# Experts' outputs added to the residual rows in memory by accumulating indirect transfers, instead of being gathered and summed in the merging stage

## The diff under test

A row of the list `xs` now has two more elements: the gate and the token's number ahead of the 64 channels. The first copies of all rows are scattered with the first gate in place; once they have landed, VectorE overwrites the gate (between the fourth and fifth of eight table heads that it copies meanwhile), and the second copies are scattered. Slots that no row takes carry gate zero and a number in 512 spare rows behind `h1`. In the experts' stage VectorE takes gates and numbers of a block out of its input, multiplies the block's output by the gate in the operation that takes it from PSUM, and GpSimd adds the block's rows to `h1` in memory with four accumulating indirect transfers, after those of the block before have landed. The merging stage loads `h1`, normalises it in a pipeline of three groups and stores `x2` and `x2T`; the pairs' stage reads `h1` in place of `h2`.

```diff
+ROW = C + 2
...
@@ stage_route
-        rows = m.sb("rows", [CK, NCK, C])
+        rows = m.sb("rows", [CK, NCK, ROW])
+        token = m.sb("token", [CK, NCK])
+        spare = m.sb("spare", [128, SLOTS // 128 // CLEARS])
...
-                sp.dma_start(rows[:, a:b], d["x1_chunks"][:, a:b]).then_inc(rows_in, 16)
+                sp.dma_start(rows[:, a:b, ROW - C:ROW], d["x1_chunks"][:, a:b]).then_inc(rows_in, 16)
...
-            sp.wait_ge(shared, 1)
-            sp.dma_start(d["share"], share[:]).then_inc(listed, 16)
-            sp.wait_ge(placed, 1)
-            sp.dma_start(d["pos"], pos[:]).then_inc(listed, 16)
...
-        def take(eng, which, copy):
+        def take(eng, which, copy, after=None):
             for h in range(HEADS):
+                if after and h == HEADS // 2:
+                    after()
...
+            nc.vector.tensor_copy(clear[:, :, 1], spare[:]).then_inc(clear_ready, 1)
+            nc.vector.tensor_copy(rows[:, :, 1], token[:]).then_inc(named, 1)
...
-            v.sem_inc(shared, 1)
+            nc.vector.tensor_copy(rows[:, :, 0], share[:, 0]).then_inc(gated, 1)
+
+            def regate():
+                v.wait_ge(scattered, NCK * 16)
+                nc.vector.tensor_copy(rows[:, :, 0], share[:, 1]).then_inc(gated, 1)
...
-            take(v, 1, nc.vector.tensor_copy)
+            take(v, 1, nc.vector.tensor_copy, regate)
...
-            for n in range(NCK):
-                for k in range(2):
+            g.wait_ge(named, 1)
+            for k in range(2):
+                g.wait_ge(gated, k + 1)
+                for n in range(NCK):
                     g.indirect_dma_start(d["xs"], bass.IndirectOffsetOnAxis(ap=pos[:, k, n:n + 1], axis=0),
                                          rows[:, n, :], None).then_inc(scattered, 16)
...
@@ stage_experts
-                for k in range(2):
-                    sp.dma_start(xr[:, b % XB, :, k], d["xs_blocks"][b]).then_inc(x_in[b % XB], 16)
+                    sp.wait_ge(token_ready, 2 * (b - XB + 1))
+                sp.dma_start(xr[:, b % XB, :, 0:ROW], d["xs_blocks"][b]).then_inc(x_in[b % XB], 16)
+                sp.dma_start(xr[:, b % XB, :, ROW:ROW + C], d["xs_blocks"][b][:, :, ROW - C:ROW])\
+                    .then_inc(x_in[b % XB], 16)
...
+            def take_token(b):
+                v.wait_ge(x_in[b % XB], b // XB * 32 + 32)
+                if b >= MB:
+                    v.wait_ge(y_ready, b - MB + 1)
+                    v.wait_ge(stored[b % YB], b // YB * 64)
+                nc.vector.tensor_copy(gate[:, b % MB], xr[:, b % XB, :, 0]).then_inc(token_ready, 1)
+                nc.vector.tensor_copy(token[:, b % MB], xr[:, b % XB, :, 1]).then_inc(token_ready, 1)
+
             def take_y(b):
+                v.wait_ge(token_ready, 2 * b + 2)
                 v.wait_ge(y_folded, b + 1)
                 if b >= YB:
-                    v.wait_ge(stored[b % YB], b // YB * 16)
-                nc.vector.tensor_copy(yr[:, b % YB], pst[:, :, 0:C]).then_inc(y_ready, 1)
+                    v.wait_ge(stored[b % YB], b // YB * 64)
+                tt(yr[:, b % YB], pst[:, :, 0:C], gate[:, b % MB].unsqueeze(2).broadcast_to((128, 4, C)), ALU.mult)\
+                    .then_inc(y_ready, 1)
...
+                    if t == 4 and b + 1 < NSB:
+                        take_token(b + 1)
                     if t == 5 and b:
                         take_y(b - 1)
...
                 g.wait_ge(y_ready, b + 1)
-                g.dma_start(d["ys_blocks"][b], yr[:, b % YB]).then_inc(stored[b % YB], 16)
+                if b:
+                    g.wait_ge(stored[(b - 1) % YB], (b - 1) // YB * 64 + 64)
+                for c in range(4):
+                    g.indirect_dma_start(d["h1_rows"], bass.IndirectOffsetOnAxis(ap=token[:, b % MB, c:c + 1], axis=0),
+                                         yr[:, b % YB, c], None, compute_op=ALU.add).then_inc(stored[b % YB], 16)
...
@@ stage_merge (GpSimd's part and VectorE's sums and serial order go; what comes in)
+            def load(i):
+                j = i % (DEPTH + 1)
+                if i > DEPTH:
+                    sp.wait_ge(normed, (i - DEPTH) * G)
+                sp.dma_start(h[:, j], d["h1_chunks"][:, i * G:(i + 1) * G]).then_inc(h_in[j], 16)
...
+            for s in range(NG):
+                if s + DEPTH < NG:
+                    load(s + DEPTH)
+                j = s % DEPTH
+                sp.wait_ge(normed, (s + 1) * G)
+                sp.dma_start(d["x2_chunks"][:, s * G:(s + 1) * G], x2[:, j]).then_inc(stored[j], 16)
+                sp.wait_ge(xT_ready, s + 1)
+                sp.dma_start(d["x2T_flat"][:, s * G * CK:(s + 1) * G * CK],
+                             xT[:, j].rearrange("c k t -> c (k t)")).then_inc(turned_out[j], 16)
...
+            for i in range(NG + 2):
+                a, b, e = i, i - 1, i - 2
+                if group(a):
+                    v.wait_ge(h_in[a % (DEPTH + 1)], a // (DEPTH + 1) * 16 + 16)
+                if group(e):
+                    v.wait_ge(rooted, (e + 1) * norm.ROOT)
+                    if e >= DEPTH:
+                        v.wait_ge(stored[e % DEPTH], e // DEPTH * 16)
+                        v.wait_ge(x_turned, e - DEPTH + 1)
                 for k in range(norm.ROOT):
+                    if group(b):
+                        v.wait_ge(rooted, b * norm.ROOT + k)
+                        if k == 0:
+                            v.wait_ge(joined, (b + 1) * G)
+                        norm.invert(k, b % 3, rooted)
+                    c = k % G
+                    if group(a) and k < G:
+                        nc.vector.bn_stats(norm.stats[:, a % 3, c, :], h[:, a % (DEPTH + 1), c, :]).then_inc(measured, 1)
+                    if group(a) and k >= G:
+                        v.wait_ge(measured, a * G + c + 1)
+                        nc.vector.bn_aggr(norm.mv[:, a % 3, c, :], norm.stats[:, a % 3, c, :]).then_inc(joined, 1)
+                    if group(e) and k % 2:
+                        norm.scale(x2[:, e % DEPTH], h[:, e % (DEPTH + 1)], e % 3, k // 2, normed)
...
@@ stage_pairs
-                sp.dma_start(hin[:, b], d["h2"][s]).then_inc(rest_in[b], 16)
+                sp.dma_start(hin[:, b], d["h1"][s]).then_inc(rest_in[b], 16)
```

More of the change, by code:

```diff
@@ L772, in stage_route @@
     with Mem(nc, "route") as m:
+        CLEARS = NSB // 3
         router = m.sb("router", [C, E])
         x = m.sb("x", [C, NB * TOK])
-        rows = m.sb("rows", [CK, NCK, C])
+        rows = m.sb("rows", [CK, NCK, ROW])
+        token = m.sb("token", [CK, NCK])
+        spare = m.sb("spare", [128, SLOTS // 128 // CLEARS])
         order = m.sb("order", [CK, E])
@@ L783, in stage_route @@
         thin = lambda name: m.sb(name, [CK, NCK])
-        logit, rest, eq, pick, first, second, place = (wide(n) for n in (
-            "logit", "rest", "eq", "pick", "first", "second", "place"))
+        logit, rest, eq, pick, first, second = (wide(n) for n in (
+            "logit", "rest", "eq", "pick", "first", "second"))
+        place = logit
         both = wide("both")
@@ L788, in stage_route @@
         top1, top2, at, total, inv, e2, den = (thin(n) for n in ("top1", "top2", "at", "total", "inv", "e2", "den"))
-        CLEARS = 12
-        clear = m.sb("clear", [128, SLOTS * C // 128 // CLEARS])
+        clear = m.sb("clear", [128, SLOTS // 128 // CLEARS, ROW])
         share = m.sb("share", [CK, 2, NCK])
@@ L828, in stage_route @@
         consts_in, rows_in, listed = m.sem("consts_in"), m.sem("rows_in"), m.sem("listed")
-        clear_ready, cleared = m.sem("clear_ready"), m.sem("cleared")
+        clear_ready, cleared, named, gated = (m.sem(n) for n in ("clear_ready", "cleared", "named", "gated"))
         x_in = [m.sem(f"x_in{k}") for k in range(PARTS)]
-        (routed, lifted, ex_ready, masks_ready, counted, counts_ready, ranked, placed, shared, owned, dve) = (
+        (routed, lifted, ex_ready, masks_ready, counted, counts_ready, ranked, placed, owned, dve) = (
             m.sem(n) for n in ("routed", "lifted", "ex_ready", "masks_ready", "counted", "counts_ready", "ranked",
-                               "placed", "shared", "owned", "dve"))
+                               "placed", "owned", "dve"))
         scattered = m.pool_dma_sem("scattered")
@@ L855, in _ @@
                 sp.dma_start(t[:], d[n]).then_inc(consts_in, 16)
+            for t, n in ((token, "route_token"), (spare, "route_spare")):
+                sp.dma_start(t[:], d[n]).then_inc(listed, 16)
             for k in range(3):
                 a, b = k * NCK // 3, (k + 1) * NCK // 3
-                sp.dma_start(rows[:, a:b], d["x1_chunks"][:, a:b]).then_inc(rows_in, 16)
+                sp.dma_start(rows[:, a:b, ROW - C:ROW], d["x1_chunks"][:, a:b]).then_inc(rows_in, 16)
             sp.wait_ge(clear_ready, 1)
@@ L861, in _ @@
             for k in range(CLEARS):
-                sp.dma_start(slots[k], clear[:]).then_inc(cleared, 16)
```

(85 more changed lines are left out.)

## What the kernel has to compute

```python
def _L0_ffn_ref(x, router_w, w1, w2, w3):
    flat = x.reshape(-1, C)
    logits = flat @ router_w.T
    probs = jax.nn.softmax(logits, axis=-1)
    topk_probs, topk_idx = jax.lax.top_k(probs, TOP_K)
    topk_probs = topk_probs / (jnp.sum(topk_probs, axis=-1, keepdims=True) + 1e-09)
    onehot = jax.nn.one_hot(topk_idx, N_EXPERTS, dtype=flat.dtype)
    gates = jnp.einsum('nk,nke->ne', topk_probs, onehot)
    h1 = jnp.einsum('nc,ehc->neh', flat, w1)
    h3 = jnp.einsum('nc,ehc->neh', flat, w3)
    h = jax.nn.silu(h1) * h3
    y = jnp.einsum('neh,ech->nec', h, w2)
    out = jnp.einsum('ne,nec->nc', gates, y)
    return out.reshape(B, T, C)
...
h = _L0_tok_ref(x, L0_tok_W, L0_tok_b)
h = jnp.concatenate([h, txt], axis=1)
h = h + _L0_attn_ref(_layernorm(h, axis=-1), ...)
h = h + _L0_ffn_ref(_layernorm(h, axis=-1), L0_ffn_router_w, L0_ffn_w1, L0_ffn_w2, L0_ffn_w3)
h = h + _L1_attn_ref(_layernorm(h, axis=-1), ...)
h = h + _L1_ffn_ref(_layernorm(h, axis=-1), ...)
```

## Baseline

| | |
|---|---|
| median of 3 runs | 7123.63 us (7123.36 to 7132.01) |
| time of the profiled execution | 7129.62 us |
| span of the profile | 7127.8 us |
| busy share of the span | PE 87%, PEld 52%, DVE 74%, ACT 60%, POOL 38% |
| stretch of 628 to 1050 us (experts): busy | PE 411.85 us, DVE 211.50 us, POOL 29.39 us of 422 |
| stretch of 1050 to 1200 us (mostly merging): busy | PE 21.96 us, DVE 65.09 us, POOL 99.04 us of 150 |

### Its profile

How to read it: one execution, slowest core, us unless ns; L and a number is a source line. 1 busy time by engine, 2 the same in 40 slices (tenths; PEclk the granted TensorE clock), 3 DMA queues, 4 the chain that set the end, 5 groups by cost and what they waited for, 6 DMA issues and landing times.

```text
span 7127.8 us, 117034 instructions
## 1 busy us (share of the span) xinstructions
PE 6192.3 (87%) x26443; PEld 3692.7 (52%) x26443; DVE 5246.5 (74%) x19261; ACT 4279.4 (60%) x9500; POOL 2717.3 (38%) x3936
## 2 busy tenths in 40 slices
PE   6364990739999999999999999999999999999996
PEld 5252550525555555555555555555555555555554
DVE  3722544638888888888888888878888888888884
ACT  2211440426767677666767677767766676767774
POOL 0144007333434344443434343444444343434343
PEclk7566995869999999999999999999999999999996
DMA  6484433442222222222222222222222222222223
GB/s 204 99 281 121 132 113 68 99 121 56 58 54 67 73 59 59 60 72 54 64 61 68 60 60 54 61 76 62 59 59 73 54 60 61 67 65 58 56 60 77
DMA packets 457031, 563.85 MB, mean 79 GB/s; under 512 B 182995, under 2 KB 412616, under 8 KB 454243
## 3 DMA queue, kind: packets, MB, share of 16 engines
q1 hardware_dynamic: 396099, 455.12, 23.7%
q0 software_dynamic: 60192, 100.66, 5.9%
HBM read 348.01 MB, written 80.41 MB: 60 GB/s over the span
## 4 chain that ended last, share of the span: by engine, by line
PE 56%; DVE 10%; issue 7%; ACT 4%; DMA 1%; DVEq 0%; SPq 0%; ACTq 0%; POOL 0%
PE mem_ps_kv L2164 36%; PE mem_ps_z L2153 9%; DVE mem_wt L2473 4%; PE mem_ps_c L2239 3%; ACT mem_ex L2305 3%; PE mem_ps_c L2224 1%; PE mem_ps_c L2231 1%; PE mem_ps_s L2214 1%; DVE mem_mx L2529 1%; DVE mem_ps_s L2524 1%; PE mem_ps_s L2231 1%; PE mem_ps_s L2224 1%; DVE mem_ps_c L2524 1%; PE mem_ps_a L2184 1%; DVE mem_match L2617 1%
## 5 line engine op out<-in xcount | busy, mean ns | idle before, releaser
L2164 PE MATMUL mem_ps_kv<-mem_wt,mem_table 128*128 128x488 f32 x8064 | 4051.4, 584 | 202.5 <-DVE mem_wt L2473 186.1
L2305 ACT ACTIVATE mem_ex<-mem_ps_z,mem_lift 128x488 f32<-128x488 f32 x4032 | 2670.6, 665 | 902.6 <-PE mem_ps_z L2153 817.1
L2473 DVE SCALAR_TENSOR_TENSOR mem_wt<-mem_ps_z,mem_ex 128x488 f32<-128x488 f32 x4032 | 2650.4, 658 | 626.2 <-ACT mem_ex L2305 573.4
L2153 PE MATMUL mem_ps_z<-mem_Zc,mem_pick 128*128 128x488 f32 x4034 | 2725.8, 676 | 33.1 <-DVE mem_kvT L2677 18.2
L2164 PEld LDWEIGHTS mem_ps_kv<-mem_wt,mem_table 128*128 128x128 f32 x8064 | 1446.0, 189 | 1214.3 <-DVE mem_wt L2473 820.4
L2733 POOL DMA_INDIRECT mem_fetch<-lone_rows,mem_ids x1362 | 1332.1, 978 | 491.2 <-issue 418.0
L2153 PEld LDWEIGHTS mem_ps_z<-mem_Zc,mem_pick 128*128 128x128 f32 x4034 | 767.7, 190 | 668.8 <-issue 668.8
L2694 POOL TENSOR_TENSOR mem_cand<-mem_lists 122x64 f32<-122x64 f32 x635 | 131.3, 239 | 1718.1 <-DVEq L2416 1718.1
L2351 ACT ACTIVATE mem_fetch<-mem_fetch,mem_share 104x128 f32<-104x128 f32 x1376 | 543.2, 396 | 0.0
L2709 POOL TENSOR_TENSOR mem_S<-mem_S,mem_cut 122x256 f32<-122x256 f32 x127 | 77.8, 613 | 782.5 <-DVEq L2448 782.5
L2239 PEld LDWEIGHTS mem_ps_c<-mem_vv,mem_PT 91*91 91x91 f32 x3132 | 301.4, 164 | 125.7 <-issue 125.7
(11 more groups left out here) (371 smaller groups left out, 8341.2 us busy)
## 6 DMA issues: line engine op xcount, KB each, us to landing
mem_xc<-x3T_halves SPq DMA_DIRECT2D x522, 136.5 KB
mem_Zc<-mem_Zh SPq DMA_DIRECT2D x508, 122.0 KB
mem_Zc<-mem_Zl SPq DMA_DIRECT2D x508, 122.0 KB
mem_xb<-x3T_halves SPq DMA_DIRECT2D x252, 122.0 KB
moe_w<-w SPq DMA_DIRECT2D x42, 704.0 KB
mem_fetch<-lone_rows,mem_ids POOLq DMA_INDIRECT x1362
tok_patches<-in_patches SPq DMA_DIRECT2D x32, 588.0 KB, 6.9
route_raw<-in_tableT SPq DMA_DIRECT2D x8, 2048.0 KB, 14.3
```

Of the source, the lines that this page charges most:

```text
L2153: mm(ps_z[(b * NT4 + n) % RING][:, 0:BLK], pick[:, n % NT8], Zc[:, b % 2, n // NT8], start=True, stop=True).then_inc(z_done, 1)
L2164: last = mm(ps_kv[b % 2][:, 0:BLK], table[:, n], wt[:, (b * NT4 + n) % RING], start=n == 0, stop=n == NT4 - 1)
L2305: run(ex[:, k], ps_z[k][:, 0:BLK], ACT.Exp, bias=lift[:, 0:1]).then_inc(ex_ready, 1)
L2473: stt(wt[:, k], ps_z[k][:, 0:BLK], 0.0, ex[:, k], ALU.is_ge, ALU.mult).then_inc(wt_ready, 1)
```

## Expected

Stages run serially behind barriers, with merging bound by GpSimd's 156 gathers; 7124 - 127 (merging) + 8 (routing) + 7 (experts) = 7012 us. Range 6993 to 7075 us, chance of faster 0.92.

## On the chip

The kernel now needs 1.1% less time.

The changed kernel takes 7051.14 us, median of 4 runs (7046.63 to 7058.94), beside 7126.72 us before (median of 4): a ratio of 0.9894, 95% interval 0.9877 to 0.9912, so 76 us less. 112 us less were forecast; the time lies inside the stated range. The profiled execution took 7050.0 us with a span of 7048.2 us.

What follows compares the result with a forecast made beforehand.

Steps and rivals of the forecast that it cites:

- The merging term: From the experts' last copy to the last scaling: without gathers, weighted sums and store, 209 to 82 us, -127 us.
- The wait ahead of the first group: Merging stage: some 12 us before the groups, 8.0 us from copy to first gather plus 3.9 us for three more issues.
- The 13 groups: Merging stage: statistics, root and scaling, 5.4 us a group even run serially, about 70 us for 13 groups.
- Routing: Scatter, paced by GpSimd at 1.285 us per issue, must wait for the gates and halfway for a drain: +8 us.
- The drain halfway: Scatter in routing: a wait halfway for 2.4 us of landing and a rewrite, part of the +8 us.
- tables and weights: Routing: table copies that VectorE holds back end inside the second half of the scatter; no time given.
- the additions in the experts: Experts' blocks: additions landing 1 to 2 us later than a gather lengthen blocks little, +7 us.
- the right ring: Experts: a block's four additions must land before the token copies, needing about 7.5 of 7.8 us, VectorE slack about 1 us.
- The rival: Experts: accumulating transfers landing over some 4 us later than a gather add 147 us, giving 7152 us; chance of slower 0.05.

## Review

### Why the prediction was right in its direction and its range, and a third too hopeful

- **Main cause of the gain.** The merging stage went from 215.7 to 88.7 us (-127.0), because GpSimd no longer issues 156 gathers there at 1.23 us each. The kernel before with the gathers alone replaced by 13 plain loads spent 129.7 us from the experts' last output to the pairs' first matmul in place of 220.3: the gathers were 90.6 us of the gain. The changed kernel with the old serial normalisation spent 102.9 us there, with the pipeline 93.2: the pipeline is 9.7 us. The 27 us between 129.7 and 102.9 are a net figure: without the weighted sums (2.47 us a group in the timeline, 32 us in all) and the store of the sum the 13 groups fell from 105.4 to 67.5 us, and the first of them started 11 us later. Routing (+10.9 us) and above all the experts (+32.4 us) took part of the gain back.
- **The merging term, forecast at -127 us, measured -127.0: the cause was right, the exact size was luck.** Two misses cancel. The wait ahead of the first group was put at 12 us and is 24.4: the last block's additions start only when those of the block before have landed, 7.6 us after the output, and the four issues, the landing and the first load follow. The 13 groups were put at 70 us, as if run serially, and the pipeline did them in 57.6.
- **Routing, forecast +8 us, measured +10.9.** The scatter starts 5.0 us later in the stage, since the gates are computed after the positions. It also takes 5.9 us longer from first to last issue. The drain halfway, where the second copies wait for the first to land, is 1.4 us of that (2.69 us between two issues at 531.57 and 534.26, where 1.25 us is the pace). Another 3.9 us is one pause of GpSimd ahead of its 128th issue, 3.18 us before and 7.11 us in the changed kernel, in which it waited for nothing that the profile shows. VectorE stood still 54.4 us for the drain in the middle of the tables. It was still done with tables and weights at 610.8 us, ahead of the next stage at 646.9, as forecast. But the split of the experts' weights, which follows the tables, came 51 us later by it, and its transfers kept the DMA engines busy for 79% of that pause, in place of 4% before. Whether they lengthened it is not shown.
- **The step that failed: the additions in the experts, forecast +7 us, measured +32.4.** The prediction saw the right ring: output, four additions, landing, tokens of the next block, output. It sized it by transfers that do not add, with a landing from a stage that loads no weights: four issues at 1.28 us and 2.4 us of landing, about 7.5 us against 7.8 us available (the landing counts from an issue's start, so three steps between issues would have done, 6.3 us). It allowed for a landing 1 to 2 us later and put +7 us for it without a sum; that the issue itself costs more was nowhere in it. With addition the issues are 1.86 us apart (1.55 us of work each), so the fourth leaves 5.6 us behind the first in place of 3.85, and in the median block the copy that waits for its landing starts 3.5 us behind that. The ring closes in 10.8 us where a block took 10.03; over 39 blocks that is 32 us.
- **That the ring is the cause is shown, not argued.** With six buffers in place of three, and everything else alike, blocks fell from 10.63 to 9.88 us (9.84 before the change) and the kernel from 7051.1 to 7020.2 us. All else that the change put into the experts costs 1.5 us together.
- **What makes the ring long are two things.** With plain indirect writes in place of additions, issues take 0.96 us and an undisturbed write lands in 2.1 us, but blocks still took 10.36 us (7026.8 us): in one block the third and fourth write came right behind 896 KB of weights and landed in 5.0 and 5.3 us. With the weights' load moved to just ahead of a block's writes as well, blocks took 9.88 us (7007.0 us). With the load moved and the additions kept, 10.34 us (7034.2 us). Either cause alone keeps about 20 of the 32 us alive.
- **The rival, a slower kernel if an addition lands 4 us later than a gather, did not come.** In the last block, with no weights in the way, additions landed in 3.1 to 3.2 us; the gathers had taken 2.4.

Two statements of the Trainium skill bear on this. The Trainium skill's page "DMA: Bandwidth & Descriptors", under "Issuing engines are not separate DMA queues", says that transfers of all issuing engines run on the same 16 DMA engines and interleave. This case's traces agree: the plain writes landed in 2.1 us ahead of the weights and in 5.3 us behind them, though GpSimd issued the writes and SyncE the load.

The Trainium skill's page "Collectives: The Full Stack", under "The bandwidth ceiling: the fold count and why AG ≠ RS ≠ AR", says of transfers between cores that an addition in the DMA path needs two source reads, with a read descriptor for each. This case's traces show no second read, but another difference. The packets of the last block's four additions, when nothing else runs, and of the four plain writes there:

```profile
DMA packets 576, 0.13 MB, mean 14 GB/s; under 512 B 576, under 2 KB 576, under 8 KB 576
...
DMA packets 128, 0.13 MB, mean 16 GB/s; under 512 B 64, under 2 KB 64, under 8 KB 128
```

The bytes are the same. Of each transfer's packets 16 are of 4 bytes; the 128 rows go as 16 packets of 2048 bytes when they are written plainly, and as 128 packets of 256 bytes, one a row, when they are added. That this split makes the issue and the landing longer fits, but no run tests it.

### What to carry to other kernels

Work that moves off one stage's critical path into another lands in a ring of buffer waits there: add up that ring (issues, landing, the consumer's turn) against the period of the loop, and give it as many buffers as it needs; here three more buffers were worth 31 us. Take the landing from a transfer that runs beside the same loads as the new one will; the 2.4 us of a stage without the weights' load was less than half of the 5.0 to 5.3 us that the writes behind that load met. And price an accumulating transfer as such, not as a gather.

### What the hardware showed that was not expected

- An indirect transfer kept GpSimd 0.94 us for 112 rows and 0.96 us for 128, so 14% more rows cost 2%; an accumulating one took 1.55 us for the same 128 rows, and went out in 128 packets of a row each in place of 16 packets of eight rows.
- Undisturbed, 128 rows of 256 bytes landed in 2.1 us written plainly and in 3.1 to 3.2 us added.
- In a block of the changed kernel the second addition, issued half a microsecond ahead of the weights, landed in 5.9 us, the third in 4.8 and the fourth in 3.7. The last one, on which the ring depends, was hit least. Moving the load of the weights to just ahead of a block's transfers gave 11.9 us with additions and 19.7 us with plain writes.
